# Splitting the projection's f32 products into three fp32r products in a graph-convolution loop

**Trace summary.** One profiled execution on the slowest core, in us unless ns is written; L12 is line 12 of the kernel. 1 busy time (PEld: TensorE's weight loads), 2 busy tenths in 40 slices (PEclk: granted clock), 3 DMA queues, 4 the chain that ended last, 5 costly groups with the idle time before them and its releaser, 6 DMA issues.

```text
span 146.5 us, 1747 instructions
## 1 busy us (share of the span) xinstructions
PE 141.6 (97%) x661; PEld 115.2 (79%) x661; DVE 88.2 (60%) x145; ACT 36.4 (25%) x69; POOL 1.2 (1%) x9
## 2 busy tenths in 40 slices
PE   6999999999999999999999999999999999999991
PEld 1566568888788888888888888888888888888880
DVE  0565996999475367437744774377347635764431
ACT  3685060565401310230033003300320131013100
POOL 3000000000000000000000000000000000000000
PEclk9999999999999999999999999999999999999999
DMA  4993000000000000000000000000000000000033
GB/s 152 339 396 116 0 0 0 4 2 0 0 4 0 0 0 0 0 0 0 0 0 0 0 0 0 0 0 0 0 0 0 0 0 0 0 0 0 0 143 143
DMA packets 2819, 4.76 MB, mean 33 GB/s; under 512 B 256, under 2 KB 768, under 8 KB 2816
## 3 DMA queue, kind: packets, MB, share of 16 engines
q1 hardware_dynamic: 2816, 4.72, 9.0%
HBM read 3.67 MB, written 1.05 MB: 32 GB/s over the span
## 4 chain that ended last, share of the span: by engine, by line
PE 92%; DMA 3%; DVE 1%; ACT 1%; SPq 1%; issue 0%
PE bank L376 40%; PE bank L365 38%; PE bank L321 9%; DMA xyz_sb<-in_ctx_dram 3%; PE bank L334 1%; PE bank L353 1%; PE bank L346 1%; SPq L135 1%; PE bank L339 1%; PE bank L419 1%; DVE square_sum L230 0%; DVE square_sum_lo L233 0%; DVE points L281 0%; ACT squares L164 0%; ACT square_sum_hi L169 0%
## 5 line engine op out<-in xcount | busy, mean ns | idle before, releaser
L365 PE MATMUL bank<-wT,p 128*128 (+1 forms) x256 | 56.8, 379 | 0.1
L365 PEld LDWEIGHTS bank<-wT,p 128*128 128x128 f32 x256 | 48.4, 190 | 7.0 <-issue 0.3
L193 ACT CAST proj_hi<-bank 128x512 fp32r<-128x512 f32 x32 | 18.8, 587 | 84.8 <-PE bank L365 84.8
L274 DVE TENSOR_TENSOR proj_lo<-bank,proj_hi 128x512 fp32r<-128x512 f32 x32 | 21.9, 691 | 28.2 <-ACT proj_hi L193 28.2
L376 PE MATMUL bank<-near,proj_hi 128*128 128x512 f32 x128 | 35.8, 402 | 0.0
L376 PE MATMUL bank<-near,proj_lo 128*128 128x512 f32 x128 | 34.2, 389 | 0.0
L281 DVE SCALAR_TENSOR_TENSOR points<-bank,points 128x512 f32<-128x512 f32 x32 | 22.1, 692 | 17.0 <-PE bank L376 17.0
L376 PEld LDWEIGHTS bank<-near,proj_lo 128*128 128x128 f32 x128 | 24.0, 188 | 5.1
L376 PEld LDWEIGHTS bank<-near,proj_hi 128*128 128x128 f32 x128 | 23.9, 188 | 4.7
L238 DVE SCALAR_TENSOR_TENSOR p<-points 128x512 f32<-128x512 f32 x32 | 22.0, 691 | 1.0
L321 PE MATMUL bank<-xyz_sb 128*128 128x512 f32 (+3 forms) x64 | 18.5, 444 | 0.0
(11 more groups left out here) (34 smaller groups left out, 32.7 us busy)
## 6 DMA issues: line engine op xcount, KB each, us to landing
xyz_sb<-in_ctx_dram SPq DMA_DIRECT2D x8, 256.0 KB, 4.2
points<-in_x_dram SPq DMA_DIRECT2D x2, 512.0 KB, 6.2
out_dram<-points SPq DMA_DIRECT2D x4, 256.0 KB, 2.0
w_sb<-in_fside_BxSxS_dram SPq DMA_DIRECT2D x2, 256.0 KB, 6.9
```

What stands on the lines that cost most here:

```text
L193: nc.scalar.copy(proj_hi[b][:, h * HALF:(h + 1) * HALF, :], proj_ps[b][h][:, :].rearrange("q (t c) -> q t c", c=C)).then_inc(hi_ready[b], 1)
L274: nc.vector.tensor_tensor(proj_lo[b][:, tiles, :], proj_ps[b][h][:, :].rearrange("q (t c) -> q t c", c=C), proj_hi[b][:, tiles, :].bitcast ...
L365: mm = nc.tensor.matmul(to, p[b][:, t, rows(m)], weight(t), start=(t == 0), stop=(t == CT - 1))
```

**Old kernel.**

| | us |
|---|---|
| time, median of 3 runs | 149.49 (149.23 to 150.81) |
| span of the profiled execution | 146.5 |
| PE busy | 141.6 (97%) |
| DVE busy | 88.2 (60%) |
| ACT busy | 36.4 (25%) |
| POOL busy | 1.2 (1%) |
| chain that ended last: PE, mix products (L376) | 40% of the span |
| chain that ended last: PE, projection products (L365) | 38% of the span |

**Task.**

```python
for i in range(NUM_BLOCKS):            # run twice, 2 x 4 steps
    shortcut = points
    p = _lrelu(points)                 # slope 0.01
    g = _group_point(p, idx_t)
    c = jnp.einsum('oi,bin->bon', w_center[i], p)
    gn = jnp.einsum('oi,bikn->bokn', w_neighbor[i], g)
    points = (c + gn.sum(axis=2)) / (K + 1.0) + shortcut
```

**Patch.** From step 1 on, `p` is split into a high part and a negated low part, and so is the weight; the projection becomes three fp32r products (high by high and low by low into one PSUM bank pair, a middle product of sums into another). ScalarE scales the first sum, VectorE subtracts the second, giving `proj` in SBUF, which is split as before. GpSimd forms the middle operand `p_mid`. `points` stays in PSUM, where the mixes accumulate; VectorE adds `x` there once, one tile at a time. The weights are divided by 9 beforehand and are laid out transposed by the host. In the prologue VectorE's mask pass goes; `near` is made from `marked` by ScalarE, and GpSimd adds the point itself. Semaphores, buffers and the first step's split are left out below.

```diff
+UP = 2.0 ** 12
+EPS = 2.0 ** -12
+SHRINK = 1.0 - 2.0 ** -13
...
+        points = [[bank[0], bank[1]], [bank[2], bank[3]]]
+        first_proj_ps = [[bank[4], bank[5]], [bank[6], bank[7]]]
+        main_ps = [bank[4], bank[5]]
+        mid_ps = [bank[6], bank[7]]
         gram_ps = [[bank[0], bank[1], bank[2], bank[3]], [bank[4], bank[5], bank[0], bank[1]]]
...
+            def p_mid_tile(b, t, s):
+                pool.wait_ge(p_neg_lo_ready[b], nth(s, t))
+                nc.gpsimd.tensor_tensor(p_mid[b][:, t, :], p_hi[b][:, t, :].bitcast(F32),
+                                        p_neg_lo[b][:, t, :].bitcast(F32), ALU.add).then_inc(p_mid_ready[b], 1)
+            def add_self(b):
+                for r in range(NT):
+                    pool.wait_ge(near_copied[b], r + 1)
+                    nc.gpsimd.tensor_tensor(near[b][:, r, rows(r)], near[b][:, r, rows(r)].bitcast(F32),
+                                            ident[:, :], ALU.add).then_inc(near_ready[b], 1)
...
+            pool.wait_ge(w_hi_ready, W_COUNT)
+            pool.wait_ge(w_ninth_ready, W_COUNT)
+            for s in range(W_COUNT):
+                nc.gpsimd.tensor_tensor(w_neg_lo[:, s, :, :], w_hi[:, s, :, :].bitcast(F32), w_ninth[:, s, :, :],
+                                        ALU.subtract).then_inc(w_neg_lo_ready, 1)
...
+            add_self(0)
+            add_self(1)
+            with pool.Fori(1, STEPS) as s:
+                for b in range(B):
+                    for t in range(CT):
+                        p_mid_tile(b, t, s)
...
             def make_near(b):
                 for r in range(NT):
-                    act.wait_ge(maskT_done[b], r + 1)
-                    nc.scalar.copy(near[b][:, :, rows(r)],
-                                   maskT_ps[b][r][:, :].rearrange("q (t n) -> q t n", n=P)).then_inc(near_ready[b], 1)
+                    act.wait_ge(markedT_done[b], r + 1)
+                    nc.scalar.activation(near[b][:, :, rows(r)],
+                                         markedT_ps[b][r][:, :].rearrange("q (t n) -> q t n", n=P), ACT.Relu,
+                                         scale=TAKEN_SCALE, bias=taken_bias[:, 0:1]).then_inc(near_copied[b], 1)
...
+            def slope(b, t, s):
+                act.wait_ge(mixed[b], (s - 1) * CT + t + 1)
+                nc.scalar.mul(p_slope[b][:, t, :], points[b][t][:, :], UP * SLOPE).then_inc(slope_ready[b], 1)
+            def p_hi_tile(b, t, s):
+                act.wait_ge(p_up_ready[b], nth(s, t))
+                nc.scalar.mul(p_hi[b][:, t, :], p_up[b][:, t, :], SHRINK / UP).then_inc(p_hi_ready[b], 1)
+            def scale_main(b, h, s):
+                act.wait_ge(main_done[b], nth(s, h))
+                nc.scalar.mul(main_up[b][:, tiles_of(h), :], main_ps[h][:, :].rearrange("q (t c) -> q t c", c=C),
+                              1.0 + EPS).then_inc(main_up_ready[b], 1)
+            def split_hi(b, h, s):
+                act.wait_ge(proj_ready[b], nth(s, h))
+                nc.scalar.copy(proj_hi[b][:, tiles_of(h), :], proj[b][:, tiles_of(h), :]).then_inc(hi_ready[b], 1)
+            def step(s, slope_of):
+                slope_of(0, 0)
+                p_hi_tile(0, 0, s)
+                slope_of(0, 1)
+                p_hi_tile(0, 1, s)
+                slope_of(1, 0)
+                p_hi_tile(1, 0, s)
+                slope_of(1, 1)
+                scale_main(0, 0, s)
+                p_hi_tile(1, 1, s)
+                scale_main(0, 1, s)
+                split_hi(0, 0, s)
+                split_hi(0, 1, s)
+                scale_main(1, 0, s)
+                scale_main(1, 1, s)
+                split_hi(1, 0, s)
+                split_hi(1, 1, s)
...
-                dve.wait_ge(top8_marked, k)
-                nc.vector.tensor_scalar(out=mask[b][:, r, :], in0=marked[:, b, r, :], scalar1=TAKEN, scalar2=None,
-                                        op0=ALU.is_equal).then_inc(mask_ready[b], 1)
...
+            def add_x(b, t):
+                dve.wait_ge(mixed[b], t + 1)
+                nc.vector.tensor_tensor(points[b][t][:, :], points[b][t][:, :], x_sb[b][:, t, :],
+                                        ALU.add).then_inc(seeded[b], 1)
+            def p_up_tile(b, t, s):
+                dve.wait_ge(slope_ready[b], nth(s, t))
                 nc.vector.scalar_tensor_tensor(
-                    out=points[b][:, t, :], in0=mix_ps[b][t][:, :], scalar=1.0 / (NEIGHBOURS + 1),
-                    in1=points[b][:, t, :], op0=ALU.mult, op1=ALU.add).then_inc(updated[b], 1)
+                    out=p_up[b][:, t, :], in0=points[b][t][:, :], scalar=UP, in1=p_slope[b][:, t, :],
+                    op0=ALU.mult, op1=ALU.max).then_inc(p_up_ready[b], 1)
+            def p_neg_lo_tile(b, t, s):
+                dve.wait_ge(p_hi_ready[b], nth(s, t))
+                nc.vector.scalar_tensor_tensor(
+                    out=p_neg_lo[b][:, t, :], in0=p_hi[b][:, t, :].bitcast(F32), scalar=UP, in1=p_up[b][:, t, :],
+                    op0=ALU.mult, op1=ALU.subtract).then_inc(p_neg_lo_ready[b], 1)
+            def join(b, h, s):
+                dve.wait_ge(main_up_ready[b], nth(s, h))
+                dve.wait_ge(mid_done[b], nth(s, h))
+                nc.vector.tensor_tensor(proj[b][:, tiles_of(h), :], main_up[b][:, tiles_of(h), :],
+                                        mid_ps[h][:, :].rearrange("q (t c) -> q t c", c=C),
+                                        ALU.subtract).then_inc(proj_ready[b], 1)
+            def split_lo(b, h, s):
+                dve.wait_ge(hi_ready[b], 2 * s + h + 1)
+                nc.vector.tensor_tensor(proj_lo[b][:, tiles_of(h), :], proj[b][:, tiles_of(h), :],
+                                        proj_hi[b][:, tiles_of(h), :].bitcast(F32), ALU.subtract).then_inc(lo_ready[b], 1)
+            def projection(s):
+                join(0, 0, s)
+                join(0, 1, s)
+                split_lo(0, 0, s)
+                split_lo(0, 1, s)
+                join(1, 0, s)
+                join(1, 1, s)
+                split_lo(1, 0, s)
+                split_lo(1, 1, s)
...
+            with dve.Fori(2, STEPS) as s:
                 for b in range(B):
                     for t in range(CT):
-                        update(b, t, s - 1)
-                        dve.wait_ge(updated[b], (s - 1) * CT + t + 1)
-                        leaky(b, t)
-                for b in range(B):
-                    split_lo(b, s)
...
+            def project(b, s, w):
+                for h in range(2):
+                    if b == 1:
+                        pe.wait_ge(main_up_ready[0], nth(s, h))
+                    for t in range(CT):
+                        if h == 0:
+                            pe.wait_ge(p_hi_ready[b], nth(s, t))
+                        for i in range(HALF):
+                            nc.tensor.matmul(main_ps[h][:, i * C:(i + 1) * C], p_hi[b][:, t, rows(h * HALF + i)],
+                                             w_hi[:, w, t, :], start=(t == 0 and i == 0), stop=False, skip_group_check=True)
+                        if h == 0:
+                            pe.wait_ge(p_neg_lo_ready[b], nth(s, t))
+                        for i in range(HALF):
+                            mm = nc.tensor.matmul(main_ps[h][:, i * C:(i + 1) * C], p_neg_lo[b][:, t, rows(h * HALF + i)],
+                                                  w_neg_lo[:, w, t, :], start=False, stop=(t == CT - 1),
+                                                  skip_group_check=True)
+                    mm.then_inc(main_done[b], 1)
+                for h in range(2):
+                    if b == 1:
+                        pe.wait_ge(proj_ready[0], nth(s, h))
+                    for t in range(CT):
+                        if h == 0:
+                            pe.wait_ge(p_mid_ready[b], nth(s, t))
+                        for i in range(HALF):
+                            mm = nc.tensor.matmul(mid_ps[h][:, i * C:(i + 1) * C], p_mid[b][:, t, rows(h * HALF + i)],
+                                                  w_mid[:, w, t, :], start=(t == 0 and i == 0), stop=(t == CT - 1),
+                                                  skip_group_check=True)
+                    mm.then_inc(mid_done[b], 1)
...
+            def mix(b, o, s):
+                for h in range(2):
+                    for part, ready in ((proj_hi[b], hi_ready[b]), (proj_lo[b], lo_ready[b])):
+                        if o == 0:
+                            pe.wait_ge(ready, 2 * s + h + 1)
+                        for i in range(HALF):
+                            m = h * HALF + i
+                            mm = nc.tensor.matmul(points[b][o][:, :], part[:, m, rows(o)], near[b][:, m, :],
+                                                  start=False, stop=(h == 1 and part is proj_lo[b] and i == HALF - 1),
+                                                  skip_group_check=True)
+                mm.then_inc(mixed[b], 1)
+            def step(s, w):
+                for b in range(B):
```

(233 more changed lines are left out.)

26 lines of the change are left out of this document (9 added, 17 removed).

**Outcome.** Change in run time: -5.3%.

The changed kernel takes 141.3 us (median; 141.06 to 141.77), the kernel before, timed beside it, 149.36 us: a ratio of 0.9467, 95% interval 0.9404 to 0.9529, faster by 5.3%. The profiled span went from 146.5 to 139.7 us.

The account below looks back on a forecast made before the run. The loop of VectorE and ScalarE was to bound the kernel at 13.5 us per step; 4.7 us from seven steps and 0.5 us from the prologue took 149.5 to 144.3 us, predicted as 144.5 us, range 140.5 to 150 us.

Parts of the forecast that it names:

- the sum behind it: Whole kernel: 149.5 us less 5.2 us, from 4.7 us over seven loop steps and 0.5 us in the prologue, gives 144.3 us.
- TensorE's floor: Loop: TensorE needs 5.4 us for 48 projection products plus 7.1 us for mixes, 12.5 us per step, 1.7 us less.
- The prediction's own row on weight loads: Loop, TensorE: loads follow each other every 0.12 us even with two columns, said not to forbid 0.11 us per product.
- VectorE's round: Loop: four tiles with waits for ScalarE, 8.2 us, plus join and split, 5.5 us, become the limit; 13.5 us per step taken.
- back-to-back starts: Loop: VectorE's operations starting without gaps would make its step 13.3 us, against 13.7 us if nothing overlaps.
- The prologue's 0.5 us: Prologue: mask pass and weight transposes go, but TensorE is busy and GpSimd's addition lengthens near; 0.5 us gained.
- The way to a slower kernel: Loop: GpSimd additions of 3 us or more, or slowing VectorE, raise the step to about 14.7 us, giving 153 us.
- the row behind the estimate: Loop, GpSimd: 0.206 us for a one-operand quarter-size operation, from which p_mid tiles were estimated at 1 to 2 us each.

**Why the prediction was right on the direction and short on the size.**

I forecast 144.5 us (the sum behind it, a saving of 5.2 us, gives 144.3), and 141.3 was measured, a saving of 8.1. That lies inside the stated range of 140.5 to 150 us, 0.8 us from its fast end. The way was right; the saving was forecast at two thirds of what came, and two errors partly cancelled: the loop gave more than I said, the prologue nothing.

- **Main cause, foreseen in kind.** The projection's f32 products are slow per column, and three fp32r products replace each. In the old kernel with only that put in, with no split formed (so that the projection is not the reference's) and no new order, the step fell from 14.18 to 13.04 us and the time from 148.9 to 141.1 us; the whole change gives a step of 13.12 us and 141.3 us. The other parts (halves, PSUM accumulation, the work on ScalarE and GpSimd) make the three products stand for the f32 one, and they cost 0.08 us per step, and 0.8 in the first (13.82 us). In the trace 16 f32 products take 6.91 us from the first weight load of the projection to that of the mixes, 0.43 us each, against 0.12 us for one fp32r product of the same shape: 3.6 times, so three cost 0.36 us where one f32 product cost 0.43. The Trainium skill, "FP8 and Floating Point Precision", section "TensorE Precision Notes", says that true FP32 takes four passes through the array; the measured 3.6 is near that, and below it.
- **TensorE's floor was set too low.** The prediction gave TensorE 12.5 us per step: 5.4 for 48 products at 0.11 us (which would be 5.3) and 7.1 for the mixes. Measured are 5.74 and 7.28, a floor of 13.02 us. The 7.1 was what the timeline's record of the old projection, 7.07 us, left of the step, and that record runs past the start of the mixes; by the weight loads the projection was 6.91 and the mixes 7.26. And half the columns is not half the time: 0.12 us at 256 columns, 0.227 at 512. The prediction's own row on weight loads, 0.12 us apart, already stood above the 0.11 it took; no run separates what the loads and what the columns cost. The error did not move the forecast, which took its step from VectorE.
- **VectorE's round was set a little too long: this is the term that was mis-sized.** "This loop of VectorE and ScalarE becomes the limit, not TensorE", at 13.5 us per step, was half right. The round is the limit, but at 13.12 us, below even the 13.3 us given for back-to-back starts (tiles of 1.99 us for 2.05, join and split 5.16 us for 5.5), and only 0.10 us above TensorE's floor. With 0.96 us of middle products per step left out the step stayed at 13.14 us; with VectorE's proj_lo also cut to 8 elements it was 12.90. So the saving per step, forecast at 0.65 to 0.7 us, was 1.06, and the loop gave 6.7 us where 4.7 was forecast (step 1 took 13.82 us, as TensorE waits there for batch 1's second tile).
- **The prologue's 0.5 us did not come.** The loop begins at 43.94 us, as before at 43.95. The mask pass and the weight transposes went, but batch 0's norm products now stand behind its third distance tile, a move that the diff above leaves out and that no part of the prediction had looked at, and TensorE waits 1.23 us for keys. With the norms alone put back that wait vanished, the loop began at 43.23 us and the kernel took 140.46 us. How much the move costs is open: three executions that all have the wait began their loop at 43.08 to 44.01 us.
- **The way to a slower kernel did not happen.** I had named GpSimd additions of 3 us or more, or a VectorE slowed by them. An addition takes 1.294 us, inside the 1 to 2 estimated. That was partly luck: the row behind the estimate was a memset, which reads nothing (0.206 us for a quarter of the size), and the step up from it was a guess. The last addition ends only some 0.2 us before its product needs it. VectorE's operations stayed at 0.68 to 0.69 us; but those that run beside an addition, p_up and join, read one operand from PSUM, and p_neg_lo and the split, with both operands in SBUF, hardly overlap an addition (under 0.1 us): whether those would slow beside one is not shown. The Trainium skill, "GPSIMD Engine Reference", section "Elementwise — side-by-side cycle accounting", gives a two-input add as 1.96 times VectorE's time at 2048 elements; here, at 512, it is 1.294 against 0.692 for p_neg_lo, 1.87 times.
- **Left open.** The timed saving, 8.1 us (7.0 to 8.9 by the interval), is larger than the 6.8 us between the two profiled spans. Part of that is the old kernel's profiled execution: its span of 146.5 us is shorter than those of all seven later runs of that kernel (146.8 to 148.6, median 146.9; median time 148.88 us). Against the changed kernel's four (139.3 to 139.9, median 139.5) the spans differ by 7.4 us, and the times by 7.6. The loop accounts for 6.7 of that; no run told where the rest lies, and the landing of the first loads, which moved one start by 0.65 us, may be part of it.

**What to carry to other kernels.**

When TensorE is busy without a gap and its products are f32, count the passes: here three fp32r products of 256 columns (0.36 us) beat one f32 product (0.43 us), because the split could be formed under other products. Before counting on such a gain, lay out each helper engine's round with its waits on the others, not its busy share: here VectorE was 71% busy and its round was as long as the step. Once two rounds tie, shortening one can give nothing: 0.96 us less of TensorE per step left the step at 13.14 us. (VectorE's alone was not shortened in any run; by TensorE's floor of 13.02 us that could have given 0.10 us at most.)

**What I had not expected.**

- Two limits came out 0.10 us apart, 13.02 us for TensorE and 13.12 for VectorE's round with its waits. Shortening them by 1 and 2 us together brought the step only to 12.90, with VectorE waiting for ScalarE at three more places.
- The start of the loop varied by 0.65 us between two runs with the old prologue, because one 256 KB load landed 4.66 us after its issue rather than 4.01, and by 0.93 us among three with the new one. Differences of that size in a prologue need the row that explains them.
